# Four graph layers on eight cores: another order until the Euler steps, other PSUM banks, loads from two engines, and the last residual added in PSUM

## The chip, the cores and the metric

The kernel is one program for the 8 cores of one Trainium2 chip. The batch is split over the cores: each core computes 2 of the 16 batch elements from its own slice of `x` and the whole adjacency matrix, and the cores exchange nothing. Time is device microseconds (us) of the slowest core. Each core has five instruction streams that run beside each other and meet only through semaphores: TensorE (PE, matrix products into the eight PSUM banks), VectorE (DVE), ScalarE (ACT), GpSimd (POOL) and SyncE (SP, which here only issues transfers).

## What is computed

`x` is (16, 512, 128), `adj` (512, 512) with equal nonzero entries in a row. Cut to what matters, the reference is:

```python
x = layernorm(x + L0(x))      # h = relu(conv(x, w1)); h = relu(conv(h, w2)); (x + h) * 0.5
                              # conv(x, w) = x @ w_loop + adj @ (x @ w_neigh) + b
x = layernorm(x + L1(x))      # h = x @ fc.T + b; 8 times:
                              # h += dt * (sigmoid(alpha) * 0.5 * (adj @ h - h) + h @ w_eff - h + x0)
x = layernorm(x + L2(x))      # adaptive = softmax(relu(node_vec1 @ node_vec2)); row sums of adj and
                              # adaptive scale x; the seven scaled copies @ W + b
x = layernorm(x + L3(x))      # 256 edges (src, dst): attention over 4 heads among each src's edges,
                              # weighted sum of values scattered to src, @ W_out.T
```

Layernorm is over the last axis (128 channels), without weights. `w_eff` is `w * clip(d, 0, 1) @ w.T`.

## The kernel before

The program is written by hand, engine by engine. The table `ORDER` (line 33) lists for each engine its steps in the order in which they run; a step is a small function of the same name under that engine's block, and a number behind its name says for which node block, batch element, half or layer it runs. Each step waits for exactly what it needs (`wait_ge` on a count of another engine's finished operations, looked up by name) and raises its own engine's count. Nothing schedules the steps at run time: what stands earlier in the table runs earlier, and an instruction that waits holds everything behind it on its engine.

Nodes lie on the 128 partitions in four blocks (`NB = 4`), the two batch elements side by side, so a block of an activation is 128x256. A float32 operand of a product is split into a high part in the reduced format fp32r and a low remainder, and a product is the sum of three terms (high by high, high by low, low by high; `three`). So every activation that enters PE passes ACT (the high copy, names ending in `H`) and then DVE or POOL (the subtraction for the low part, names ending in `L`). The adjacency is scaled by its row maxima (DVE step `r`), cast to `b_hi` (`bh`), transposed on PE (`bt`, `L1218`) and copied by ACT to `BTH`.

The stages up to the eight Euler steps, with their step names:

- Loads, all issued by SP (line 348), first `xT0`, then three adjacency blocks. `xT0` holds the first layer's weights and the transposed `x` of the first batch element (row name `x_pack`), `adj0` to `adj3` are the four blocks of rows.
- First convolution: PE's `loop` and `z` make products with the weights, `n1hi` (`L1235`), `n1mid` and `n1lo` the products with the transposed adjacency. DVE and ACT add and split the result, half by half (`h1`, `hlo`; `L813`, `L625`, `L818`).
- Second convolution: `pair2` on PE, `z2` on ACT and DVE (`L826`, and the loop part at `L829`), `neigh2` on PE (`L1288` for high, `L1302` for low parts) and on DVE (`L876` and `L881`).
- First layernorm by halves: `stats`, `chain`, `norm` on DVE, `rstd` (logarithm and exponential, `L689` and `L692`) and two of four blocks of `norm` on ACT, `shift` (`L855`) on DVE, the normalization at `L868`.
- Beside these, the matrices of the eight Euler steps are folded into powers of one 128x128 matrix (`v`, `pw0` to `pw2`), into the columns `VC` and `SV` (`vc` on ACT, `sv` on PE and ACT, a chain from `sv.6` down to `sv.0`), and into the factors `Q` (`q.0` to `q.4` on PE, copies on ACT, low parts on POOL at `L423`).
- The normalized `X` is transposed (`t1.0`, `t1.1`; `L1319`), split (`TH`, `TL`), and multiplied by the factors (`g.0.0`, `g.0.1`; `L1339`). ACT's `init` copies the result to `gH` and `g`, DVE forms `gL`, and the first Euler step `hi.7` begins.

The logits of the second graph layer are one product of `nv_r` with itself by quarters of the partitions. `nv_r` is split by ACT (`nv`) and by POOL's step `nv` (`L495`), three subtractions, issued after POOL's `q.2`.

At places PE is given dummy products (`awake`, `L1130`), whose result nobody reads. `AWAKE` names for each group a PSUM bank and what it waits for. The groups used in the first stages are `awake.0` (128x128 by `ones`, bank 0), `awake.6` (the same operands, bank 0, waiting for ACT's copy `bt.0` of that bank) and `awake.1`.

At the end PE's `scatter` (`L1525`) sums the weighted edge values into one bank per node block. DVE's `scatter` adds `X` (`L1090`) and stores `F`; `stats` (`L839`), `chain`, `rstd` and `norm` follow in three groups: blocks 0 and 1, block 2, block 3. ACT normalizes the first group (`L701`), DVE the other two, and SP issues three stores.

The tables that give the banks are `Q_BANK`, `SV_BANK` and `AWAKE`; `SCALAR_CHUNKS` says which 128x128 pieces ACT normalizes, and `GROUPS` how the blocks are grouped in a layernorm. The lines that issue the loads are:

```python
for what in ("xT0", "adj0", "adj1", "adj2", "xT1", "adj3", "w", "w2", "x", "nv", "ends", "l2", "l3"):
    dst, src = loads[what]
    sync.dma_start(dst, src).then_inc(loaded[what], 16)
```

## Time and profile before

| what | us |
| --- | --- |
| median of 3 runs (136.1 to 136.7) | 136.29 |
| profiled execution | 137.02 |
| its span, slowest core (the cores span 132.7 to 135.2) | 135.2 |
| outside the span | 1.82 |
| PE busy (815 matrix products) | 118.0 (87%) |
| DVE busy | 99.3 (73%) |
| ACT busy | 69.1 (51%) |
| POOL busy | 56.5 (42%) |

The span goes from a core's first to its last instruction. PE's ends are modelled. A line such as `L1130` is a line of the kernel before; where a helper issues the instruction (`L516` is ACT's `copy`, `L1108` PE's `products`) the operands tell the steps apart. The chain of waits is the work that ended last, followed back from the last instruction. The brackets at a row's end give the time for which the engine did nothing ahead of it, and the arrow what released it. The granted clock is the share of full speed (2.4 GHz) that TensorE was given.

### The profile page before, as it was taken

What the parts mean: (1) busy time and instruction counts of PE and PEld (TensorE: products, weight loads), DVE (VectorE), ACT (ScalarE), POOL (GpSimd) and SP (SyncE); (2) the same over time, 40 slices, a digit from 0 to 9 for tenths busy, and PEclk for the clock granted to TensorE, in tenths of its full rate; (3) what the DMA queues carried; (4) which work ended last, traced back from release to release, by engine and by line L of the source; (5) the groups of instructions that cost most, each with busy time, mean ns of one, the idle gap of its engine ahead of it and who ended that gap; (6) DMA issues with size and microseconds to landing.
All of it is one profiled execution on the core that took longest, in us unless ns stands there. A gap on an engine that the chain in (4) does not pass through costs nothing.

```text
span 135.2 us, 2504 instructions; the slowest of 8 cores (132.7 to 135.2 us)
## 1 busy us (share of the span) xinstructions
PE 118.0 (87%) x815; PEld 105.8 (78%) x815; DVE 99.3 (73%) x304; ACT 69.1 (51%) x196; POOL 56.5 (42%) x83
## 2 busy tenths in 40 slices
...
GB/s 133 153 292 320 276 11 5 0 2 7 0 0 0 5 0 0 7 0 0 7 0 0 95 65 0 0 0 5 0 2 0 7 0 0 0 0 0 0 0 155
DMA packets 2478, 5.23 MB, mean 39 GB/s; under 512 B 288, under 2 KB 928, under 8 KB 2464
## 3 DMA queue, kind: packets, MB, share of 16 engines
q1 hardware_dynamic: 2304, 4.53, 12.1%
...
q8 instruction: 8, 0.13, 0.4%
q14 instruction: 6, 0.05, 0.1%
HBM read 4.53 MB, written 0.52 MB: 37 GB/s over the span
## 4 chain that ended last, share of the span: by engine, by line
PE 70%; ACT 10%; DVE 9%; DMA 5%; issue 4%; SPq 1%; DVEq 0%
PE ps L1108 16%; PE ps L1288 13%; PE ps L1302 13%; PE ps L1339 9%; PE ps L1130 8%; DMA adj_sb<-in_adj 5%; PE ps L1434 3%; PE ps L1422 2%; ACT TH L516 2%; DVE X L868 2%; ACT X L701 2%; PE ps L1525 1%; ACT b_hi L516 1%; PE ps L1218 1%; DVE F L1090 1%
## 5 line engine op out<-in xcount | busy, mean ns | idle before, releaser
L431 POOL TENSOR_TENSOR gL<-g,gH 128x256 fp32r<-128x256 f32 x21 | 16.2, 801 | 16.7 <-ACT gH L516 16.6
L1288 PE MATMUL ps<-gH,BTH 128*128 128x256 f32 x128 | 17.0, 286 | 0.0
L1302 PE MATMUL ps<-gL,BTH 128*128 128x256 f32 x128 | 16.7, 283 | 0.0
L516 ACT ACTIVATE gH<-g 128x256 fp32r<-128x256 f32 x28 | 10.9, 415 | 10.2 <-DVE g L908 9.6
L1302 PEld LDWEIGHTS ps<-gL,BTH 128*128 128x128 f32 x128 | 16.0, 191 | 0.1
L1288 PEld LDWEIGHTS ps<-gH,BTH 128*128 128x128 f32 x128 | 15.9, 190 | 0.1
L908 DVE SCALAR_TENSOR_TENSOR g<-ps,cols,addend 128x256 f32<-128x256 f32 x28 | 12.1, 479 | 3.8 <-PE ps L1302 3.4
L902 DVE SCALAR_TENSOR_TENSOR addend<-g,cols,ps 128x256 f32<-128x256 f32 x32 | 13.1, 469 | 0.0
L1130 PE MATMUL ps<-BTH 128*128 128x512 f32 x47 | 12.5, 400 | 0.0
L1339 PE MATMUL ps<-QH,TH 128*128 128x256 f32 (+1 forms) x40 | 11.2, 280 | 0.5 <-ACT SV L516 0.5
L1339 PE MATMUL ps<-QL,TH 128*128 128x256 f32 (+1 forms) x40 | 11.1, 279 | 0.0
L1339 PE MATMUL ps<-QH,TL 128*128 128x256 f32 (+1 forms) x40 | 11.1, 278 | 0.0
L1130 PE MATMUL ps<-ones 128*128 128x128 f32 x38 | 7.3, 373 | 3.2 <-POOL ones L375 1.8
L423 POOL TENSOR_TENSOR QL<-Q,QH 128x256 fp32r<-128x256 f32 (+1 forms) x5 | 3.4, 680 | 15.1 <-ACT Q L516 15.1
L1130 PEld LDWEIGHTS ps<-BTH 128*128 128x128 f32 x47 | 8.5, 188 | 1.5
L1130 PEld LDWEIGHTS ps<-ones 128*128 128x128 f32 x38 | 6.8, 278 | 3.5 <-POOL ones L375 1.8
L777 DVE TENSOR_REDUCE cols<-adj_sb 128x1 f32<-128x512 f32 x4 | 2.7, 683 | 7.5 <-DMA adj_sb<-in_adj 7.5
L1339 PEld LDWEIGHTS ps<-QH,TH 128*128 128x128 f32 x40 | 7.6, 189 | 0.7 <-POOL nv_r L495 0.6
L1339 PEld LDWEIGHTS ps<-QL,TH 128*128 128x128 f32 x40 | 7.6, 189 | 0.1
L1339 PEld LDWEIGHTS ps<-QH,TL 128*128 128x128 f32 x40 | 7.6, 189 | 0.0
L689 ACT ACTIVATE logs<-moments,cols 128x4 f32<-128x4 f32 (+1 forms) x10 | 2.9, 292 | 7.0 <-DVE moments L847 7.0
L915 DVE TENSOR_TENSOR gL<-g,gH 128x256 fp32r<-128x256 f32 x7 | 5.7, 810 | 0.7 <-ACT gH L516 0.2
...
## 6 DMA issues: line engine op xcount, KB each, us to landing
adj_sb<-in_adj SPq DMA_DIRECT2D x4, 256.0 KB, 6.9
...
x_pack<-in_x_pack SPq DMA_DIRECT2D x1, 256.0 KB, 7.1
w_pack<-in_w_pack SPq DMA_DIRECT2D x1, 256.0 KB, 8.6
out_x<-X SPq DMA_DIRECT2D x1, 256.0 KB, 2.4
```

Source lines behind the costliest of these rows:

```text
L423: G.tensor_tensor(QL[:, 2 * j:2 * j + n_q, :], Q[j % 2][:, 0:n_q, :], raw(QH[:, 2 * j:2 * j + n_q, :]), ALU.subtract).then_inc(pool_done, 1)
L431: G.tensor_tensor(gL[new][:, a], g[new][:, a], raw(gH[new][:, a]), ALU.subtract).then_inc(pool_done, 1)
L516: return A.activation(out_, in_, ACT.Copy, **more)
L902: done(V.scalar_tensor_tensor(addend[:, a], g[(EULER_STEPS - 1 - s) % 2][:, a], c_neg[:, a:a + 1], two_q(a)[:, s % 2], ALU.mult, ALU.add))
L908: done(V.scalar_tensor_tensor(flat(to[:, a]), wide(a), c_r[:, a:a + 1], flat(addend[:, a]), ALU.mult, ALU.add))
L915: done(V.tensor_tensor(gL[new][:, VECTOR_LOW], g[new][:, VECTOR_LOW], raw(gH[new][:, VECTOR_LOW]), ALU.subtract))
L1108: last = T.matmul(out_, lhs_t, rhs, start=first and i == 0, stop=i == len(terms) - 1)
L1130: T.matmul(ps[:, bank, 0:operands[1].shape[1]], *operands, start=True, stop=True)
L1288: T.matmul(wide(a), BTH[:, m, block_of(a)], z[:, m], start=m == 0 and a % 2 == 0, stop=False, skip_group_check=True)
L1302: last = T.matmul(wide(a), BTH[:, m, block_of(a)], zl[:, m], start=False, stop=a % 2 == 1 and m == NB - 1, skip_group_check=True)
L1339: last = T.matmul(two_q(a)[:, 0:n, b, :], lhs_t, rhs, start=b == 0 and i == 0, stop=b == GB - 1 and i == 2, skip_group_check=True)
L1434: return T.matmul(ps[:, 4 + b, :], part[:, m, b, :], ends_hot[:, m, :, :], start=start, stop=stop)
```

## The change

- **Loads.** ACT issues `adj0`, `xT1` and `adj3` before its first table load. SP issues `xT0 adj1 adj2 w w2 x nv ends l2 l3`.
- **Order until the Euler steps.** All four lists change. On PE, `awake.6.3` is gone and `awake.0` comes three times (13, 2 and 1 products) with its bank changed from 0 to 3; `v` goes ahead of `n1mid`; `sv`, `q` and `pw2` are spread anew around `neigh2`, `t1` and `g`. On ACT, `rdiag` is cut into one step a block, and the `vc` copies move later. On DVE, `own.1` moves behind the first halves of `h1`.
- **Banks.** `q.1` and `q.2` move to banks 6 and 1, `sv.2` and `sv.3` to bank 0, `pw0` and `pw1` to bank 4. The waits that guard the banks change with them: `q.0` waits for `own.1`, `q.1` for the second convolution's loop part, `q.2` and `sv.4` for sums of `neigh2`.
- **Logits' low half.** POOL's step `nv` moves from behind `q.2` to before `q.0`. It waits for `neg_n` and for DVE's last low half of `h1` (`h1_lo.1.1`).
- **Two swaps on POOL.** `w2` goes ahead of `fc`, `s1` ahead of `split3.0`.
- **The residual at the end.** A new PE step `base` multiplies an identity in fp32r by the high and low parts of `x` that are already in `gH[0]` and `gL[0]`, into the banks into which `scatter` then adds. DVE's step `scatter` is gone. Statistics and normalization of the last layer read PSUM (`normed`).
- **The last layernorm.** It has two groups (blocks 0 and 1, blocks 2 and 3). ACT normalizes block 0 of the first and block 2 of the second, DVE blocks 1 and 3. SP stores blocks 0 and 1 together and block 3; ACT stores block 2.

The diff, cut to its core. The tables of `ORDER` are shown below by the order in which the instructions stand.

```diff
-    "tensor": """awake.0.16 loop.0 z.0 bt.0 bt.1 awake.6.3 bt.2 z.1 bt.3 loop.1 n1hi.0 rrow chk n1hi.1 n1mid n1low v n1lo.0
+    "tensor": """awake.0.13 loop.0 z.0 bt.0 bt.1 awake.0.2 z.1 bt.2 awake.0.1 bt.3 loop.1 n1hi.0 rrow n1hi.1 chk v n1mid
...
+        def normed(i, a, b):
+
+            if i == 3:
+                return ps[:, SCATTER_BANK[a], block_of(b)]
+            return (X if i == 0 else F)[:, a, b, :]
...
-        Q_BANK = (5, 4, 7, 3, 3)
-
-        SV_BANK = (0, 0, 0, 6, 6, 4, 4)
+        Q_BANK = (5, 6, 1, 3, 3)
+
+        SV_BANK = (0, 0, 0, 0, 0, 4, 4)
...
-                         (2, 2): (), (3, 0): (0, 1, 2, 3), (3, 1): (), (3, 2): ()}
-
-        GROUPS = (((0, 1), (2, 3)),) * 2 + (((0, 1), (2,), (3,)),) * 2
+                         (2, 2): (), (3, 0): (0, 1), (3, 1): (4, 5)}
+
+        GROUPS = ((0, 1), (2, 3)), ((0, 1), (2, 3)), ((0, 1), (2,), (3,)), ((0, 1), (2, 3))
...
-        AWAKE = ((0, "ones", 0), (2, "loop2", NB - 1), (4, "t.0", NB - 1), (3, "t2_lo.1", 1), (1, "l2_s.3", 0),
-                 (1, "shares", 0), (0, "bt.0", 0), (0, "conv2.1", 1))
+        AWAKE = ((3, "ones", 0), (2, "loop2", NB - 1), (4, "t.0", NB - 1), (3, "t2_lo.1", 1), (1, "l2_s.3", 0),
+                 (4, "mix", 1), (0, "bt.0", 0), (0, "conv2.1", 1))
...
-            for what in ("xT0", "adj0", "adj1", "adj2", "xT1", "adj3", "w", "w2", "x", "nv", "ends", "l2", "l3"):
+            for what in ("xT0", "adj1", "adj2", "w", "w2", "x", "nv", "ends", "l2", "l3"):
...
-                gp.wait_ge(pool_done, pool["q_lo.2", 0])
+                gp.wait_ge(pool_done, pool["neg_n", 0])
+                gp.wait_ge(dve_done, dve[f"h1_lo.{GB - 1}.1", 0])
                 for rows_of, i in ((slice(64, 128), 0), (slice(32, 64), 1), (slice(96, 128), 1)):
                     ins = G.tensor_tensor(nv_r[rows_of, i, :], nv[rows_of, i, :], raw(nv_r[rows_of, i, :]), ALU.subtract)
...
+            for what in ("adj0", "xT1", "adj3"):
+                dst, src = loads[what]
+                ac.dma_start(dst, src).then_inc(loaded[what], 16)
             A.preload_act_table_set("natural_log_exp_and_others")
...
-            def rdiag():
+            def rdiag(a):
...
+            def store():
+
+                normalized(ac, 3, 2)
+                ac.dma_start(out[:, 2:3], X[:, 2:3]).then_inc(y_stored, 16)
...
-            def scatter(h):
-                for a in (2 * h, 2 * h + 1):
-                    dv.wait_ge(pe_done, pe["scatter", a])
-                    done(V.tensor_tensor(flat(F[:, a]), ps[:, SCATTER_BANK[a], 0:W], flat(X[:, a]), ALU.add))
...
                 if j == 0:
-                    pt.wait_ge(act_done, act["v4", 0])
+                    pt.wait_ge(dve_done, dve["own.1", 0])
                 elif j == 1:
-                    pt.wait_ge(dve_done, dve["own.0", 0])
+                    pt.wait_ge(dve_done, dve["loop2", NB - 1])
                 elif j == 2:
-                    pt.wait_ge(act_done, act["vc.8", 0])
+                    pt.wait_ge(dve_done, dve["conv2.1", 1])
...
-                if j == 0 and h == 1:
-                    pt.wait_ge(act_done, act["sv.3", 0])
+                if j == 0:
+                    pt.wait_ge(act_done, act[("sv.5", "vc.8")[h], 0])
+                    if h == 1:
+                        pt.wait_ge(act_done, act["q.1", 0])
...
+            def base(a):
...
+                for i, part in enumerate((gH[0], gL[0])):
+                    T.matmul(ps[:, SCATTER_BANK[a], 0:W], ident_r[:, :], part[:, a], start=i == 0, stop=False)
...
-                                            start=i == 0 and e == 0, stop=i == 1 and e == EB - 1)
+                                            start=False, stop=i == 1 and e == EB - 1)
```

POOL, from the folded matrices' first factors to the first copies of the attention vector. `QL` belongs to `q.0` to `q.2`, `nv_r` is the logits' low half. Before:

```order
L409 TENSOR_SCALAR FCN<-w_pack,cols 128x128
L413 TENSOR_TENSOR w2L<-w_pack,w2H 128x256
L418 TENSOR_TENSOR neg_n<-ident,power 128x128
L423 TENSOR_TENSOR QL<-Q,QH 128x256 x3
L495 TENSOR_TENSOR nv_r<-nv,nv_r 64x512
L495 TENSOR_TENSOR nv_r<-nv,nv_r 32x512 x2
L449 COPY a_pad<-w_pack 32x1 x4
```

In the kernel after the change the same stretch of POOL reads:

```order
L422 TENSOR_TENSOR w2L<-w_pack,w2H 128x256
L418 TENSOR_SCALAR FCN<-w_pack,cols 128x128
L427 TENSOR_TENSOR neg_n<-ident,power 128x128
L505 TENSOR_TENSOR nv_r<-nv,nv_r 64x512
L505 TENSOR_TENSOR nv_r<-nv,nv_r 32x512 x2
L458 COPY a_pad<-w_pack 32x1 x4
L432 TENSOR_TENSOR QL<-Q,QH 128x256 x3
```

The three `nv_r` subtractions and the four small copies have moved ahead of the three `QL`.

PE, from the products with `z2L` (the low terms of `neigh2`) to the first transposes of the normalized `X`. The one with `power` is `pw2`, `FCN` and `CENTRE` are `q`, `neg_n` is `sv`, `BTH 128x512` are dummies. Before:

```order
L1302 MATMUL ps<-z2L,BTH 128x256 x16
L1108 MATMUL ps<-VC,dt_diag 128x128
L1108 MATMUL ps<-SV,neg_n 128x128
L1108 MATMUL ps<-power 128x512
L1108 MATMUL ps<-VC,FCN 128x128
L1108 MATMUL ps<-SV,CENTRE 128x128
...
L1130 MATMUL ps<-BTH 128x512 x2
L1319 MATMUL ps<-ident,X 128x128 x4
```

Left out are eight more products of 128x128 (the rest of `q.1`, `sv.3` and `q.2`). The same stretch of PE after the change:

```order
L1311 MATMUL ps<-z2L,BTH 128x256 x16
L1118 MATMUL ps<-ident,FCN 128x128
L1118 MATMUL ps<-VC,FCN 128x128
L1118 MATMUL ps<-dt_diag,CENTRE 128x128
L1118 MATMUL ps<-power 128x512
L1118 MATMUL ps<-VC,dt_diag 128x128
L1118 MATMUL ps<-SV,neg_n 128x128
L1140 MATMUL ps<-BTH 128x512
L1328 MATMUL ps<-ident,X 128x128 x4
```

Between the two, twelve products of 128x128, one of 128x512 and two dummies have become five, one and one.

ACT, from its last normalization of the first half to `init` (`gH`, `g`). `TH` is the split of the second transposes. Before:

```order
L701 ACTIVATE X<-X,shift,rstds 128x128 x2
L516 ACTIVATE SV<-ps 128x128
L516 ACTIVATE TH<-ps 128x2x128 x2
L516 ACTIVATE SV<-ps 128x128
L516 ACTIVATE gH<-ps 128x256
L516 ACTIVATE g<-ps 128x256
```

After the change ACT has, from the same transposes on:

```order
L529 ACTIVATE TH<-ps 128x2x128 x2
L529 ACTIVATE SV<-ps 128x128
L529 ACTIVATE VC<-ps 128x128 x2
L529 ACTIVATE QH<-ps 128x256
L529 ACTIVATE Q<-ps 128x256
L529 ACTIVATE SV<-ps 128x128 x2
L529 ACTIVATE gH<-ps 128x256
L529 ACTIVATE g<-ps 128x256
```

Seven copies now stand between `TH` and `gH`, where one stood; the last `SV` is the copy of `sv.0`, which PE makes behind `g.0.1`.

## Rows read from the trace of the kernel before

**Rows 1.** Cores: us from first to last instruction, mean granted TensorE clock.

```profile
core 0: 132.7 us, clock 0.982
...
core 2: 135.2 us, clock 0.977
```

**Rows 2.** Timeline, core 2, early: start, us, what, [idle before <-releaser].

```profile
1.76 5.85 PE L1130 MATMUL ps<-ones 128*128 128x128 f32 x32 [1.76 <-POOL ones L375]
...
3.85 0.42 ACT L516 ACTIVATE w1H<-x_pack 128x256 fp32r<-128x256 f32 x1 [1.83 <-DMA x_pack<-in_x_pack]
...
8.56 0.69 DVE L777 TENSOR_REDUCE cols<-adj_sb 128x1 f32<-128x512 f32 x1 [2.30 <-DMA adj_sb<-in_adj]
...
12.57 1.44 PE L1130 MATMUL ps<-ones 128*128 128x128 f32 x6 [1.47 <-ACT BTH L516]
...
18.02 1.20 PE L1235 MATMUL ps<-BTH,z1H 128*128 128x512 f32 x4
```

**Rows 3.** Timeline, core 0, the same dummies and first product.

```profile
11.50 0.94 PE L1130 MATMUL ps<-ones 128*128 128x128 f32 x6 [1.40 <-ACT BTH L516]
...
15.31 1.20 PE L1235 MATMUL ps<-BTH,z1H 128*128 128x512 f32 x4
```

**Rows 4.** Timeline, core 4, the same dummies.

```profile
11.71 1.65 PE L1130 MATMUL ps<-ones 128*128 128x128 f32 x6 [1.46 <-ACT BTH L516]
```

**Rows 5.** Windows, core 2: PE, PEld, DVE, ACT, POOL busy, PEclk, DMA, GB/s.

```profile
13.00:14.00 1.00, 1.00 (x6) 1.00 (x6) 1.00 (x2) 0.01 (x1) 0.82 (x1) 0.50 0.94 274
```

**Rows 6.** Timeline, core 2, 27 to 45 us.

```profile
27.95 0.42 DVE L818 SCALAR_TENSOR_TENSOR h1L<-h,h1H 128x256 fp32r<-128x256 f32 x1 [1.57 <-ACT h1H L625]
...
30.75 1.66 DVE L826 SCALAR_TENSOR_TENSOR z2L<-ps,cols,z2H 128x256 fp32r<-128x256 f32 x4 [0.74 <-ACT z2H L516]
...
33.95 0.88 DVE L876 SCALAR_TENSOR_TENSOR F<-ps,cols,F 128x256 f32<-128x256 f32 x2
...
39.51 0.60 PE L1319 MATMUL ps<-ident,X 128*128 128x128 f32 x4
...
43.87 0.63 PE L1319 MATMUL ps<-ident,X 128*128 128x128 f32 x4 [0.79 <-DVE X L868]
```

**Rows 7.** Chain of waits, core 2, in time order: start, us, what.

```profile
34.87 2.21 PE ps L1108 x14
...
47.06 1.90 PE ps L1288 x16
```

**Rows 8.** Timeline, core 2, POOL and DVE from 40.9 to 44 us.

```profile
40.99 1.28 POOL L495 TENSOR_TENSOR nv_r<-nv,nv_r 64x512 fp32r<-64x512 f32 x1
...
41.33 0.97 DVE L855 SCALAR_TENSOR_TENSOR shift<-moments,rstds 128x4 f32<-128x4 f32 x1 [0.22 <-ACT rstds L692]
...
42.35 1.33 POOL L495 TENSOR_TENSOR nv_r<-nv,nv_r 32x512 fp32r<-32x512 f32 x1
...
42.48 1.29 DVE L868 TENSOR_SCALAR X<-X,moments,rstds 128x128 f32<-128x128 f32 x1
```

**Rows 9.** Timeline, core 2, the end.

```profile
127.07 0.76 DVE L1090 TENSOR_TENSOR F<-ps,X 128x256 f32<-128x256 f32 x2 [1.09 <-PE ps L1525]
...
129.69 1.65 ACT L701 ACTIVATE X<-F,shift,rstds 128x128 f32<-128x128 f32 x4 [0.23 <-DVE shift L855]
...
131.80 1.12 DVE L868 TENSOR_SCALAR X<-F,moments,rstds 128x128 f32<-128x128 f32 x4 [1.08 <-ACT rstds L692]
```

**Rows 10.** Timeline, core 2, first two copies of ACT's init.

```profile
45.16 0.38 ACT L516 ACTIVATE gH<-ps 128x256 fp32r<-128x256 f32 x1
...
45.42 0.39 ACT L516 ACTIVATE g<-ps 128x256 f32<-128x256 f32 x1
```

**Rows 11.** Groups by form, DVE: busy us, mean ns of one | idle before.

```profile
L935 DVE SCALAR_TENSOR_TENSOR w_sum<-ps,w_sum 128x128 f32<-128x128 f32 x1 | 0.3, 292 | 0.0
L936 DVE SCALAR_TENSOR_TENSOR w_sum<-l_pack,w_sum 128x128 f32<-128x128 f32 x1 | 0.3, 291 | 0.0
```

**Rows 12.** DMA issues, core 3: count, KB each, median us to landing.

```profile
adj_sb<-in_adj SPq DMA_DIRECT2D x1, 256.0 KB, 5.3
```

More of the change, by code:

```diff
@@ L33 @@
 ORDER = {
-    "tensor": """awake.0.16 loop.0 z.0 bt.0 bt.1 awake.6.3 bt.2 z.1 bt.3 loop.1 n1hi.0 rrow chk n1hi.1 n1mid n1low v n1lo.0
-        n1lo.1 pw0 pair2.0 sv.6 pw1 pair2.1 sv.5 q.0 neigh2 sv.4 pw2 q.1 sv.3 q.2 awake.1.2 t1.0 sv.2 sv.1 g.0.0
-        t1.1 sv.0 g.0.1 hi.7 soft.0 g.1.0 lo.7 g.1.1 hi.6 lo.6 q.3 hi.5 soft.1 g.2.0 lo.5 g.2.1 hi.4 edges lo.4 q.4
-        turn hi.3 g.3.0 lo.3 g.3.1 hi.2 lo.2 weights hi.1 g.4.0 lo.1 g.4.1 picked hi.0 lo.0 awake.2.15 t2.0 l2.0
-        t2.1 l2.1 l2.2 l2.3 awake.3.16 score0 gather0 awake.4.2 gather qv.0 score qv.1 awake.4.6 spread turnsum
-        awake.3.3 share awake.5.1 wout awake.5.2 scatter""",
```

108 lines of the change are left out of this document (62 added, 46 removed).

## The prediction

> **What bounds the kernel now.** I read the cores first [rows 1]: the profiled core spans 135.2 us, the quickest 132.7. Their timelines differ only until PE starts the first product with the transposed adjacency (`n1hi.0`): 18.02 us on core 2 [rows 2], 15.31 on core 0 [rows 3]; from there both take 117.2 to 117.4. So the metric is the early stage of the unluckiest core plus a common rest. The profiled execution took 137.02 us, 1.82 outside its span; the median of the runs is 136.29, so a usual run has a slowest core 0.73 luckier than this one. I sum against 137.02 and compare the result with 136.29.
>
> Second, the early timeline. DVE's maxima wait for adjacency rows (8.56), and PE waits for `BTH` because the dummies `awake.6.3` write the bank that ACT is reading [rows 2]. PE stood idle 1.47 us there on core 2 and 1.46 on core 4 [rows 2, 4], and on these two alone the granted clock then was 0.50, the lower of the two levels (1.2 GHz) [rows 5]; with 1.40 idle core 0 kept the full 2.4 GHz [rows 3].
>
> Third, the middle. The chain leaves PE: DVE's last `h1L` ends at 28.37, `z2L` starts at 30.75, DVE then works without a gap to the first `F` of `neigh2` (33.95), PE gets its transposes at 39.51 and 43.87 [rows 6], and the first of the eight steps runs 47.06 to 48.96 [rows 7]. Fourth, within that, POOL and DVE exclude each other [rows 8]. From 49 to 94 us PE has no gaps, and the table leaves that part alone. Fifth, the end: DVE adds, takes statistics, ACT normalizes four blocks, DVE the other four [rows 9].
>
> **The change, part by part.**
>
> *Start.* The two load queues run together. `xT0` landed at 3.85 alone; with `adj0` beside it I take 4.4. ACT and POOL need 2.5 us to `TL`, so PE's first product can start at 6.9; thirteen dummies are over by then (16 took 5.85 from 1.76, so 13 take 4.75, ending at 6.5) [rows 2]. Its two groups and `bt.0` last to 9.4 (2.1 and 0.44, as before). `adj1` keeps about its landing, 8.0 (8.54 before); maximum and scaling take 1.07 + 0.75, so `bt.1` runs at 9.9. From there PE has no wait left: 0.44, two dummies 0.45, `z.1` 1.3, `bt.2` 0.44, dummy 0.22, `bt.3` 0.44 end at 13.2; ACT's copy 0.6. `n1hi.0` at 13.9, 14.2 for the worst core, against 18.02: **-3.8** (bounds 13.4 and 15.0). The stall and with it the clock's fall go. Next late is PE itself.
>
> *To the last `h1L`.* Before, 28.37 - 18.02 = 10.35. `n1low`'s register read now has `v` and `n1mid` around it (0.6 us less), the second half of `h1` waits for no `SV` copy (0.4 less): 9.3, **-1.05**. `own.1` moves behind `h1` and costs 0.4 of what it could have been.
>
> *Moved low half of the logits.* It is three POOL subtractions of 1.28, 1.33 and 1.27 us. Before, the shift [128x4] waited 0.94 behind the first and the second normalization 1.2 behind the second; uncontended they take 0.04 and 0.3 [rows 8]. Now POOL starts them at the end of `h1L`, exactly when DVE begins `alpha` and `order`, eight small instructions on SBUF that took 1.7 us (28.30 to 30.00); queued behind them on DVE are `z2L`, `loop2` and all of `neigh2`, 3.2 us after which PE's transposes wait. If only an instruction with two SBUF tensors is held, as the shift was, three of the eight are: 1.65 us lost. If each single step (the normalization was one) is held too, the eight last as long as POOL's three, 4.2, and 0.95 more: 3.45 lost. Below nothing is excluded, since these eight meet no POOL work today. At 42.3 two DVE instructions passed at one hand-over; by that row I take 2.7.
> The rows show these two kinds of instruction held. The Trainium skill, "SBUF — State Buffer", section "SBUF: two separate sides", says the shared port pair is locked for a whole instruction against DVE work in a two-port mode or with two SBUF inputs. By it the sum would use 3.45 and come to 135.95; by the shift's row alone 1.65 and 134.15.
>
> DVE could start `z2L` 0.68 earlier than before, as ACT's `z2` is put ahead of `triple`: 5.58 becomes 4.9 + 2.7, **+2.0**.
>
> *From `neigh2` to the transposes.* 39.51 - 33.95 = 5.56. ACT no longer has four `VC` copies and `q.1` ahead of its logarithm; the shift still waits for `neigh2.1`: **-0.4**. But what filled PE shrinks. After the z2 products it did `sv.4 pw2 q.1 sv.3` (2.21, 14 records [rows 7]) and then `q.2` and two dummies; now `q.0 pw2 sv.5` and one dummy, 2.25 us in a hole of over 4. PE idles 2 us or more ahead of `t1.0`, longer than the idle after which the clock was 0.50 on cores 2 and 4. At the lower level `t1.0 sv.4 q.1`, 1.75 us on the path, doubles: +1.7 if the fall meets them, 0 if not. No row lies nearer to either; I take the half, **+0.85**.
>
> *`t1.0` to `t1.1`.* 4.36 before, with 1.7 of lock in it. Now ACT takes `q.1` ahead of the second deviation: PE 0.44 + 0.43 + 0.88, ACT 0.7 + 0.5, shift and port 0.35, normalization 0.88 = 4.2: **-0.15**.
>
> *`t1.1` to the end of the first high half.* 48.96 - 43.87 = 5.09. PE now has 0.44 + `sv.2` 0.43 + `q.2` 0.86 + `sv.1` 0.43 + `g.0.1` 1.4 + `sv.0` 0.43, and waits 0.25: 4.25. ACT's `init` stands behind its copy of `sv.0`, which PE makes only after `g.0.1`; before, `init` started at 45.16, under `g.0.1`. Its eight copies follow each other by 0.27 (start of the first pair 45.16, 45.42 [rows 10]), and the fourth block's high part is ready 2.0 us after the first starts; 0.3 + 2.0 + 0.46 for the last products make 7.0: **+1.9** (bounds 1.0, if PE's `sv` chain waits less, and 2.2).
>
> *End.* `base` adds eight PE products of 0.11 us, four under DVE's `mix`, four under ACT's `wout`, in place of two dummies: 0 to 0.3, I take 0.15. DVE loses its additions (0.76 ahead of the first statistics). From PE's result at 127.07: statistics 0.78 and 0.32, logarithm and root 0.55 under the second statistics, shift at 129.0; ACT two blocks 0.85 instead of four (1.65), second root, shift, two blocks on each engine, end 131.6 against 132.92 [rows 9]: -1.3. With PE's part **-1.15** (bounds -0.7, -1.5). The last store is as long.
> Statistics straight from PSUM are not in the trace; the nearest pair is the same operation with a PSUM and an SBUF source, 292 and 291 ns [rows 11]. I add nothing. The Trainium skill, "VectorE: DVE Perf Modes", section on the TRN2 errata, has 62 cycles more for a PSUM source: an estimate from that page is 0.065 us on each of ten instructions, and the end would gain 0.5 instead of 1.15.
>
> Sum: -3.8 - 1.05 + 2.0 - 0.4 + 0.85 - 0.15 + 1.9 - 1.15 = -1.8. **135.2 us**, 0.8% under the median. Its own range is 133.7 to 136.4.
>
> **Rivals.**
> *The lock does not bite* (0.15). For it: the DVE instructions are tiny, and POOL may start late. Against: the shift was as tiny. 135.2 - 2.7 = 132.5.
> *Lock and clock in full* (0.18). For: the slowest of eight cores counts, and some core will meet the fall. 135.2 + 0.75 + 0.85 = 136.8, no change.
> *Slower: the two queues starve `xT0`* (0.19). Both queues share the same engines, and on every one `adj0` or `adj1` can be the late one: `adj0` took 5.3 us to land on core 3, at 6.5 [rows 12], because transfers paused. If `xT0` is now the one caught, landing at 6.3, the first product is at 8.8 and the dummies are over 2.3 us before. The estimate above has slack up to 7.35, so 1.45 are lost, and 3.1 if the clock falls too; take 2.5: 137.7. It decides from a first product at about 8.5. Against: three cores had `xT0` by 3.85 and the others by 4.53.
> *The change does not do what it says* (0.04): the waits are only renamed, 136.3.
>
> **How the numbers follow.** Forecast 0.44, of which two thirds lie under 135.6. The measurement can tell 0.5%, so faster is below 135.6, slower above 137.0. Faster: 0.29 + 0.15 + 0.02 = 0.46. Slower: 0.17 from the starved queue, 0.05 from lock and clock, 0.03 of the forecast's tail: 0.25. Same: the rest, 0.29. The range 132.7 to 137.7 leaves out under 2 in 10.
>
> **What would show it.** On the slowest core: `n1hi.0` near 14; no clock of 0.50 before it; DVE's `alpha` and `order` stretched from 1.7 to over 4 us beside POOL's `nv_r` and `z2L` about 4.4 us behind `h1L`; a PE gap of 2 us ahead of the first transposes, with or without a 0.50 clock; `gH` starting after `g.0.1`; 4.5 us from the scatter to the last X instead of 5.85. A first product later than 8 us, an `order` of under 2.5 us, or cores that again differ by 2.5 us in the early stage would make the forecast wrong.

## The result: 5.8 us slower, and the profile after

The changed kernel takes 142.32 us (median of 4 runs, 141.28 to 143.17) against 136.50 of the kernel before in the same session: the ratio is 1.043, 95% interval 1.038 to 1.048. The forecast was 135.2, with a range up to 137.7. The profiled execution took 141.28 us, its slowest core spans 139.5, and that is what I compare with the profiled 137.02 and 135.2 of before. The ratios here leave out executions in which one die is over 1% longer than the other at a lower clock, and those over 1.5% above the fastest of their kernel; the medians keep them.

The cores again first, as in [rows 1]. Columns: span, mean granted clock.

```profile
core 1: 139.0 us, clock 0.953
...
core 6: 133.4 us, clock 0.990
core 7: 139.5 us, clock 0.953
```

They differ by 6.1 us, where before they differed by 2.5, and the two slowest here have the lowest clock. The early timeline of core 7 answers to [rows 2] and [rows 5] of before (start us, us, engine, line, what), and behind it one window of a microsecond, with the granted clock third from the right:

```profile
7.00 0.42 ACT L529 ACTIVATE w1H<-x_pack 128x256 fp32r<-128x256 f32 x1 [3.58 <-DMA x_pack<-in_x_pack]
9.59 0.47 PE L1118 MATMUL ps<-TH,w1H 128*128 128x512 f32 x1 [2.20 <-POOL TL L412]
...
19.51 1.20 PE L1244 MATMUL ps<-BTH,z1H 128*128 128x512 f32 x4
```

```profile
12.00:13.00 1.00, 1.00 (x6) 1.00 (x6) 0.90 (x4) 0.00 (x0) 1.00 (x1) 0.50 1.15 352
```

`xT0` is there at 7.0 instead of 3.85. The thirteen dummies end at 7.4, PE idles 2.20 us, and from 10.3 to 17 the granted clock is 0.50. `n1hi.0` starts at 19.51, where the forecast had 14.2 and the kernel before 18.02. Core 0 of the same run had `xT0` at 5.42, idled 0.35 and reached `n1hi.0` at 15.08:

```profile
5.42 0.42 ACT L529 ACTIVATE w1H<-x_pack 128x256 fp32r<-128x256 f32 x1 [2.00 <-DMA x_pack<-in_x_pack]
8.02 0.47 PE L1118 MATMUL ps<-TH,w1H 128*128 128x512 f32 x1 [0.35 <-POOL TL L412]
15.08 1.19 PE L1244 MATMUL ps<-BTH,z1H 128*128 128x512 f32 x4
```

The middle of core 7 (timeline, then one window; answers to [rows 6] and [rows 8]):

```profile
27.51 0.76 DVE L833 SCALAR_TENSOR_TENSOR h1L<-h,h1H 128x256 fp32r<-128x256 f32 x2 [0.15 <-ACT h1H L636]
28.44 4.03 POOL L505 TENSOR_TENSOR nv_r<-nv,nv_r 64x512 fp32r<-64x512 f32 x3 [3.89 <-DVE h1L L833]
28.60 1.14 DVE L942 TENSOR_SCALAR cols<-cols 128x4 f32<-128x4 f32 x1
29.97 1.15 DVE L973 CAST ends_col<-ends_pack 128x4 f32<-128x4 int32 x1
31.35 1.41 DVE L975 SCALAR_TENSOR_TENSOR key_row<-ends_row,node_row 128x256 f32<-128x256 f32 x1
32.87 1.66 DVE L841 SCALAR_TENSOR_TENSOR z2L<-ps,cols,z2H 128x256 fp32r<-128x256 f32 x4
40.77 0.99 PE L1328 MATMUL ps<-ident,X 128*128 128x128 f32 x4 [2.45 <-DVE X L883]
```

```profile
42.00:43.00 1.00, 1.00 (x6) 1.00 (x6) 0.48 (x2) 0.53 (x3) 0.00 (x0) 0.50 0.00 0
```

POOL's three subtractions each catch one of DVE's small instructions. They take 1.14, 1.15 and 1.41 us; the same three in the kernel before (timeline, core 2):

```profile
28.71 0.17 DVE L927 TENSOR_SCALAR cols<-cols 128x4 f32<-128x4 f32 x1
29.11 0.17 DVE L958 CAST ends_col<-ends_pack 128x4 f32<-128x4 int32 x1
29.51 0.42 DVE L960 SCALAR_TENSOR_TENSOR key_row<-ends_row,node_row 128x256 f32<-128x256 f32 x1
```

All eight last 4.65 us (28.19 to 32.84) where they lasted 1.70. `z2L` starts 4.60 us behind the end of `h1L` (2.38 before). PE then idles 2.45 us ahead of `t1.0`, and the clock is 0.50 from 41.3 to 44.5, in the products behind it. Last, `init` (timeline; the four `gH` and `g` of [rows 10]):

```profile
51.00 0.28 ACT L529 ACTIVATE SV<-ps 128x128 f32<-128x128 f32 x1 [1.48 <-PE ps L1118]
51.17 0.38 ACT L529 ACTIVATE gH<-ps 128x256 fp32r<-128x256 f32 x1
51.60 2.48 PE L1297 MATMUL ps<-gH,BTH 128*128 128x256 f32 x16 [0.64 <-ACT gH L529]
```

ACT waits 1.48 us for PE's `sv.0`, copies it from 51.00 on, and only behind it, at 51.17, comes the first `gH`. And the end (timeline; answers to [rows 9]). The scatter is over at 133.41, the last normalization starts at 136.14 and 136.25:

```profile
136.14 0.73 DVE L883 TENSOR_SCALAR X<-ps,moments,rstds 128x128 f32<-128x128 f32 x2
136.25 0.81 ACT L711 ACTIVATE X<-ps,shift,rstds 128x128 f32<-128x128 f32 x2 [0.23 <-DVE shift L871]
```

The whole difference, slowest core against slowest core (us; the spans are known to 0.1):

| stretch | before | after | moved | forecast |
| --- | --- | --- | --- | --- |
| to the start of `n1hi.0` | 18.02 | 19.51 | +1.49 | -3.8 |
| to the end of the last `h1L` | 10.35 | 8.76 | -1.59 | -1.05 |
| to the start of `z2L` | 2.38 | 4.60 | +2.22 | +2.0 |
| to the first transposes | 8.76 | 7.90 | -0.86 | -0.4 |
| to the second transposes | 4.36 | 5.70 | +1.34 | +0.7 |
| to the end of `hi.7` | 5.09 | 7.61 | +2.52 | +1.9 |
| to the end of the scatter | 78.78 | 79.33 | +0.55 | 0.15 |
| to the end | 7.46 | 6.09 | -1.37 | -1.3 |

The sum is +4.30. One row is off by 5.3 us and decides the result. The others add up to 0.8 more than their forecast; singly they are off by up to 0.6, some each way. The clock's half-share (0.85) stands in the fifth row. The other three executions were longer than the profiled one, with slowest cores of 140.4 to 141.4.

### The profile page after: what moved, and what is told of

It reads as the page before. It is cut to its first block, busy times and chain, and to the rows that moved or that the text cites. A ratio compares the mean times of both kernels' runs of the same rounds, so it can differ in the third digit from the quotient of the medians.

```text
span 139.5 us, 2510 instructions; the slowest of 8 cores (133.4 to 139.5 us)
## 1 busy us (share of the span) xinstructions
PE 121.6 (87%) x814; PEld 109.0 (78%) x814; DVE 99.9 (72%) x301; ACT 68.8 (49%) x194; POOL 56.2 (40%) x84
## 4 chain that ended last, share of the span: by engine, by line
PE 72%; DVE 10%; ACT 7%; DMA 4%; issue 3%; POOL 1%; DVEq 0%
PE ps L1118 19%; PE ps L1297 11%; PE ps L1311 11%; PE ps L1350 9%; PE ps L1140 7%; DMA x_pack<-in_x_pack 4%; PE ps L1445 3%; PE ps L1433 2%; PE ps L1328 2%; PE ps L1226 2%; DVE stats L855 2%; PE ps L1244 2%; DVE z2L L841 1%; ACT z2H L529 1%; DVE X L896 1%
## 5 line engine op out<-in xcount | busy, mean ns | idle before, releaser
L1350 PE MATMUL ps<-QH,TH 128*128 128x256 f32 (+1 forms) x40 | 11.5, 286 | 0.0
L1140 PE MATMUL ps<-BTH 128*128 128x512 f32 x44 | 11.4, 395 | 0.0
L432 POOL TENSOR_TENSOR QL<-Q,QH 128x256 fp32r<-128x256 f32 (+1 forms) x5 | 3.4, 679 | 15.2 <-ACT Q L529 15.2
L1140 PEld LDWEIGHTS ps<-BTH 128*128 128x128 f32 x44 | 8.0, 188 | 1.4
L529 ACT ACTIVATE TH<-ps 128x256 fp32r<-128x256 f32 x12 | 4.1, 382 | 3.7 <-PE ps L1445 1.9
## 6 DMA issues: line engine op xcount, KB each, us to landing
nv<-in_nv_pack SPq DMA_DIRECT2D x1, 512.0 KB, 10.6
```

The source lines that it names most:

```text
L432: G.tensor_tensor(QL[:, 2 * j:2 * j + n_q, :], Q[j % 2][:, 0:n_q, :], raw(QH[:, 2 * j:2 * j + n_q, :]), ALU.subtract).then_inc(pool_done, 1)
L529: return A.activation(out_, in_, ACT.Copy, **more)
L1140: T.matmul(ps[:, bank, 0:operands[1].shape[1]], *operands, start=True, stop=True)
L1350: last = T.matmul(two_q(a)[:, 0:n, b, :], lhs_t, rhs, start=b == 0 and i == 0, stop=b == GB - 1 and i == 2, skip_group_check=True)
```

## The experiments

### The loads: one queue or two

Theory A: two queues let other loads move beside `xT0`, so it lands late, and PE's idle time then brings the lower clock. Rival B: the new order and banks are slow. The first pair takes the split away from the changed kernel, and puts it alone into the kernel before.

```diff
 # e1_one_queue, on the changed kernel
-            for what in ("xT0", "adj1", "adj2", "w", "w2", "x", "nv", "ends", "l2", "l3"):
+            for what in ("xT0", "adj0", "adj1", "adj2", "xT1", "adj3", "w", "w2", "x", "nv", "ends", "l2", "l3"):
...
-            for what in ("adj0", "xT1", "adj3"):
-                dst, src = loads[what]
-                ac.dma_start(dst, src).then_inc(loaded[what], 16)
 # e2_two_queues_alone: the opposite edit, on the kernel before
```

> The changed kernel with all loads issued by SP again, in the order of the kernel before. Theory A (the two load queues share the engines, so xT0 gives up bandwidth to adj0 and adj1, lands at 5.3 to 7.6 instead of 3.8 to 4.5, and PE idles into the lower clock): ACT's w1H starts at 3.8 to 4.5 on every core, no granted clock of 0.50 before 18 us, n1hi.0 at 15 to 16, and 137.3 us, 0.6% above before, since the middle keeps its 2.8 us of loss. Rival B (the new order and banks of the early stage are what costs): n1hi.0 stays near 19 on some cores and the time stays at 141 to 142.

> The kernel before with one edit: ACT issues adj0, xT1 and adj3, SP the rest. Theory A: w1H starts at 5.3 to 7.6, n1hi.0 moves from 18.0 to 20 to 21 on the slowest core, the time rises by 2 to 4 us to 139 to 140.5. Rival B: within 0.5% of before, 136.5.

e1: 137.24 us (ratio 1.008, 1.003 to 1.013). `n1hi.0` starts between 14.78 and 15.21 on all eight cores. e2: 142.07 us (four runs, 141.16 to 144.76), as slow as the whole change. The timelines of the slowest core of each, e1 first (its core 2), then e2 (its core 4):

```profile
3.87 0.42 ACT L526 ACTIVATE w1H<-x_pack 128x256 fp32r<-128x256 f32 x1 [1.86 <-DMA x_pack<-in_x_pack]
...
15.07 1.21 PE L1241 MATMUL ps<-BTH,z1H 128*128 128x512 f32 x4
```

```profile
7.78 0.42 ACT L519 ACTIVATE w1H<-x_pack 128x256 fp32r<-128x256 f32 x1 [4.36 <-DMA x_pack<-in_x_pack]
...
22.37 1.20 PE L1238 MATMUL ps<-BTH,z1H 128*128 128x512 f32 x4
```

Rival B falls. The early order is a gain once the loads come from one queue: `n1hi.0` at 14.78 to 15.21 on the eight cores against 15.31 to 18.02, and no core has a clock of 0.50 before 18 us. From `n1hi.0` to the start of `hi.7` e2 takes 28.7 to 28.9 us like the kernel before, so the split costs nothing in that stretch. What `xT0` does on the eight cores falls into two groups: 4.7 to 5.1 and 7.1 to 7.8 in e2.

How much of it is the clock? Seven more dummies keep PE busy until about 9 us:

```diff
 # e3_more_dummies, on the changed kernel
-    "tensor": """awake.0.13 loop.0 z.0
+    "tensor": """awake.0.20 loop.0 z.0
```

> The changed kernel with 20 instead of 13 dummies at the start, so that PE has work until about 9 us. If the clock's fall is what makes the late xT0 dear: no 0.50 before 18 us on any core, n1hi.0 near 17.5 on the cores that stood at 19 to 19.5, and 140 us against 142. If lateness alone is the price: n1hi.0 stays at 19 or more and the time at 142.

e3: 139.19 us (four runs; ratio 1.021, 1.012 to 1.030). Core 0 had `xT0` at 7.79, later than core 7 of the changed kernel, and yet:

```profile
7.79 0.42 ACT L529 ACTIVATE w1H<-x_pack 128x256 fp32r<-128x256 f32 x1 [4.37 <-DMA x_pack<-in_x_pack]
10.39 0.48 PE L1118 MATMUL ps<-TH,w1H 128*128 128x512 f32 x1 [1.32 <-POOL TL L412]
17.44 0.73 PE L1244 MATMUL ps<-BTH,z1H 128*128 128x512 f32 x2
```

Three cores that idled 1.30 to 1.41 us kept the full clock and reached `n1hi.0` 9.65 us behind `w1H`; core 7 of the changed kernel needed 12.5. Core 2 of the changed kernel kept it too, after 1.80 us of idle time, and needed 9.63. One core of e3, idle for 2.67 us, still fell to 0.50. So of the split's price about 3 us are the clock (12.5 less 9.65, and 142.32 less 139.19), and the rest is lateness.

Then the question what makes `xT0` late. e11 and e12 are built on the one-queue kernel with a later `order` (e5, below: 134.47 us).

```diff
 # e11_after_table, on e5
             A.preload_act_table_set("natural_log_exp_and_others")
+            for what in ("adj0", "xT1", "adj3"):
+                dst, src = loads[what]
+                ac.dma_start(dst, src).then_inc(loaded[what], 16)
 # e12_not_adj0, on e5: the same three lines ahead of the table load, with
+            for what in ("xT1", "adj3"):
```

> The run with the late order, with the loads issued by two engines again, but ACT's three behind its table load, so that xT0 has a start of 1.3 us. Theory A (bandwidth is shared among what is in flight): xT0 is mostly through when adj0 comes, w1H starts at 4.0 to 5.5, n1hi.0 at 14.5 to 16, 134 to 135.5 us. Rival: any second queue delays the first, however late it starts: w1H at 5.3 to 7.6 again, n1hi.0 up to 19, 138 us or more.

> The run with the late order, with ACT issuing only xT1 and adj3 ahead of its table load, and adj0 back behind xT0 on SP. Theory A: any transfer that starts together with xT0 takes from it, so w1H starts at 4.7 to 7.5, n1hi.0 reaches 17 or more on some core, 137 to 139 us. Rival (it is adj0 and adj1, the same matrix that all eight cores read at once, that holds xT0 up): w1H at 3.8 to 4.9, 134.5 us.

e11 did not make its condition. ACT's first load was issued at 0.76 us, 0.03 behind `xT0`, though it stands behind the table load (timeline, core 1):

```profile
0.72 1.28 ACT L523 ACT_TABLE_LOAD   x1 [0.72 <-PEq L1616]
0.73 0.38 SPq L357 DMA_DIRECT2D x_pack<-in_x_pack  x1
0.76 0.39 ACTq L526 DMA_DIRECT2D adj_sb<-in_adj  x1
```

It is a second look at the split as it was: a median of 138.44 us (twelve runs, 136.16 to 146.14) against 134.47 for its base. The ratios are 1.009 (1.004 to 1.014) and 0.988, but the first rests on five of the twelve runs, all under 138. e12: 139.51 us (137.6 to 140.7, four runs) against 134.47, `xT0` at up to 6.96 and `n1hi.0` at up to 19.44. So it need not be `adj0`; `xT1` in flight beside `xT0` does the same.

The last pair parts the queue from the bytes. e13 keeps two engines but lets ACT issue only when `xT0` is there; e14 keeps one engine but puts `adj0` ahead of `xT0`.

```diff
 # e13_fetch_later, on e5
-    "scalar": """w1 xt.0 bh.0
+    "scalar": """w1 xt.0 fetch bh.0
+            def fetch():
+                arrived(ac, "xT0")
+                for what in ("xT1", "adj3"):
+                    dst, src = loads[what]
+                    ac.dma_start(dst, src).then_inc(loaded[what], 16)
 # e14_adj0_first, on e5
-            for what in ("xT0", "adj0", "adj1", "adj2", "xT1", "adj3", "w", "w2", "x", "nv", "ends", "l2", "l3"):
+            for what in ("adj0", "xT0", "adj1", "adj2", "xT1", "adj3", "w", "w2", "x", "nv", "ends", "l2", "l3"):
```

> The run with the late order (one queue, 134.47 us), but xT1 and adj3 are issued by ACT, and only behind ACT's copies of xT0, so that nothing is in flight beside xT0 except what SP queued behind it. Theory A (what is late is xT0, and it is late because of what is in flight beside it): w1H at 3.8 to 5.1 on every core as with one queue, no 0.50 before 18 us, 134 to 135.5 us, though two engines issue loads. Rival (a second queue costs whenever it is used, by what it does to adj1 and adj2): n1hi.0 up to 17 or more, over 136.5 us.

> The run with the late order (one queue), with adj0 issued ahead of xT0. Theory A in bytes: some 0.95 MB had moved when xT0 was there in the changed kernel, 0.6 to 0.7 MB with one queue and xT0 first; here xT0 is there when its own 0.38 MB and adj0's 0.25 MB are through, with what runs ahead of them 0.7 to 0.9 MB: w1H at 4.7 to 7, n1hi.0 up to 16 to 19, 136 to 138 us. Rival (it is the second queue and not the bytes ahead of xT0): w1H under 5.1, 134.5 us.

e14: 138.58 us (137.94 to 140.06, four runs). One queue, and the same spread: `xT0` at 4.57 and 4.65 on two cores, 5.5 to 5.7 on two, 6.8 to 7.4 on four. The second queue is not needed for it. Core 3 first and then core 0, each by its timeline and by half-microsecond windows (GB/s last):

```profile
4.57 0.42 ACT L526 ACTIVATE w1H<-x_pack 128x256 fp32r<-128x256 f32 x1 [2.56 <-DMA x_pack<-in_x_pack]
```

```profile
4.00:4.50 0.50, 0.50 (x5) 0.50 (x4) 0.43 (x3) 0.00 (x0) 0.00 (x0) 1.00 1.28 45
4.50:5.00 0.50, 0.50 (x6) 0.50 (x6) 0.16 (x1) 0.43 (x2) 0.00 (x0) 1.00 0.00 0
```

```profile
7.11 0.42 ACT L526 ACTIVATE w1H<-x_pack 128x256 fp32r<-128x256 f32 x1 [5.10 <-DMA x_pack<-in_x_pack]
```

```profile
5.00:5.50 0.50, 0.50 (x4) 0.50 (x4) 0.00 (x0) 0.00 (x0) 0.00 (x0) 1.00 0.32 33
```

Both cores show a stretch in which hardly a byte moves, 4.0 to 5.0 on the one and about 5.0 to 5.5 on the other. On core 3 `xT0` is through by then, on core 0 it is not, and lands 1.6 us behind the end of that stretch. In the changed kernel, summed over half-microsecond windows, 0.94 MB had moved on core 7 by 7.0 and 1.01 MB on core 0 by 5.5, against 0.58 MB by 4.0 on core 2 of the kernel before: `xT0` is 0.38 MB of that in each case. So theory A holds in this form: `xT0` is later by what moves ahead of it or beside it.

The pause is only part of the difference between the cores. Core 7 of the changed kernel moved 0.32 MB by 4.0 us where core 0 moved 0.55 MB, and its slowest half microsecond behind that (5.0 to 5.5) still had 105 GB/s, a dip and not a stop. That the pause itself adds the 1.5 to 2 us between the two groups is read from such windows and forced by no run. Why transfers pause or slow down there, and why one core is further on by then than another, no run here shows.

e13: 142.69 us (ratio 1.048). `xT0` came at 3.92 to 5.85, under 5.1 on six cores of eight as theory A has it, but my time was wrong by 8 us. The timeline of its core 7 and its load of `xT1` (KB, us from issue to landing):

```profile
3.93 0.41 ACTq L716 DMA_DIRECT2D x_pack<-in_x_pack  x1
14.51 0.63 ACT L526 ACTIVATE TH<-x_pack 128x512 fp32r<-128x512 f32 x1 [7.08 <-DMA x_pack<-in_x_pack]
```

```profile
x_pack<-in_x_pack ACTq DMA_DIRECT2D x1, 256.0 KB, 10.6
```

A load issued at 3.93 took 10.6 us for 256 KB: all seven loads that SP had issued before it landed first, the last of them `x` (issued at 3.51, landed at 12.63). I had looked at what is in flight beside `xT0`, and not at what `xT1` meets. The rival named in that expectation (a second queue costs whenever it is used) has the sign right, but the row that shows the price is `xT1`'s own landing. SP's `x` took 9.1 us as well, so what e13 shows is the price of issuing `xT1` late, behind `w`, `w2` and `x`; it does not tell whether the second engine adds to it.

The Trainium skill says in "DMA: Bandwidth & Descriptors", section "Issuing engines are not separate DMA queues", that loads from any issuing engine end on the same 16 DMA engines and interleave, and that a second issuer saves only issue time. The trace agrees: what the split saves is SP's 0.4 us for each issue. The whole split, with what the later `xT0` brings about, costs 142.07 against 136.25.

### POOL's subtractions beside alpha and order

Theory C: POOL's instructions hold DVE's. The base is e1 (137.24), and `z2L` starts 4.61 us behind `h1L` there. Either side can be moved away.

```diff
 # e5_order_late, on e1
-        hlo.1.0 hlo.1.1 alpha order z2 neigh2.0 ... t1.0 norm.0.1 t1.1 rank.0 init
+        hlo.1.0 hlo.1.1 z2 neigh2.0 ... t1.0 norm.0.1 t1.1 alpha order rank.0 init
 # e8_low_half_back, on e1
-    "gpsimd": """... negn nv apad q.0 q.1 q.2 g.7
+    "gpsimd": """... negn q.0 q.1 q.2 nv apad g.7
-                gp.wait_ge(pool_done, pool["neg_n", 0])
-                gp.wait_ge(dve_done, dve[f"h1_lo.{GB - 1}.1", 0])
+                gp.wait_ge(pool_done, pool["q_lo.2", 0])
```

> Loads from SP alone as in the run with one queue (137.24 us, its z2L starting 4.6 us behind the last h1L), and DVE's alpha and order moved behind t1.1, where DVE has nothing to do. Theory C (POOL's three subtractions hold the eight small DVE instructions): z2L about 1.9 us behind the last h1L, n1hi.0 to hi.7 shorter by 2.5 us, 134.8 us. Rival D (POOL holds whatever DVE does beside it, z2L too, which has a PSUM and an SBUF source): the lock moves onto z2L, under 1 us gained, over 136.3.

> The run with one queue, with POOL's low half of the logits back behind q.2. Theory C: alpha and order take 1.7 us again and z2L starts 1.9 to 2.4 us behind the last h1L (4.6 before); where q.0 to q.2 now end, the three subtractions fall on the second shift and normalization or on rank and init, which costs up to 1.3 us: 135.3 to 136.2 us. Rival: the late z2L comes from ACT's order and not from POOL, 137.2 us.

e5: 134.47 us, ratio 0.988 (0.983 to 0.992). e8: 135.12 us, ratio 0.994 (0.991 to 0.997). In both `z2L` starts 2.2 us behind `h1L`, and `n1hi.0` to `hi.7` takes 28.4 us on all eight cores, against 30.6 to 32.1 in e1. The timeline of core 4 of e5:

```profile
23.43 4.03 POOL L505 TENSOR_TENSOR nv_r<-nv,nv_r 64x512 fp32r<-64x512 f32 x3 [3.89 <-DVE h1L L830]
25.43 1.66 DVE L838 SCALAR_TENSOR_TENSOR z2L<-ps,cols,z2H 128x256 fp32r<-128x256 f32 x4 [2.17 <-ACT z2H L526]
```

Theory C stands and rival D falls: `z2L`, whose first source is in PSUM, took its usual 1.66 us with POOL subtracting throughout. Taking the lock away gives back 2.4 us (4.61 less 2.2), and not the whole 2.95 by which the eight instructions were longer: without them `z2L` waits for ACT's `z2H`, until 2.17 us behind `h1L`. In the changed kernel the lock caught a TENSOR_SCALAR and a CAST, which read one tensor, and an instruction with two. The Trainium skill, "SBUF — State Buffer", section "SBUF: two separate sides", names two-port modes and two SBUF inputs as what meets POOL's lock, for the whole instruction; `z2L` takes one of its two tensors from PSUM. By that rule the trace agrees. It does not agree with the 3.45 that I had drawn from it: one DVE instruction is held per POOL instruction, and at each hand-over one more passes behind it (`L943` of 0.16 us, `L974` of 0.28, `L976` of 0.16).

e8 cost 0.4 us of it again later (from the end of `hi.7` to the end of the scatter 79.73 instead of 79.32, core 4 of each), so e5 is the better of the two. Both took the idle time ahead of `t1.0` down to 1.65 us, and no core fell to 0.50 there; that is part of the 2.8 us by which e5 beats e1.

### The idle time ahead of the first transposes

```diff
 # e6_awake, on e1
-        ... sv.5 awake.1.1 t1.0
+        ... sv.5 awake.1.9 t1.0
```

> The run with one queue, with nine dummies of 128x512 instead of one ahead of t1.0. Theory E (PE's idle time of 2.4 us there brings the lower clock on some cores, and with it the 1.3 to 1.5 us by which their n1hi.0 to hi.7 is longer): no granted clock of 0.50 on any core between 36 and 42 us, n1hi.0 to hi.7 30.6 us on all eight, 135.9 us. Rival: the spread has another cause, then 30.6 and 31.9 both stay and the time stays at 137.2; dummies that run into t1.0 would add up to 0.4.

In e1 five of eight cores had 31.8 to 32.1 us from `n1hi.0` to the start of `hi.7` and a clock of 0.50 at 37 to 39; in e6 all eight have 30.6 and none that clock (window 37 to 38, core 2 of each, e1 first):

```profile
37.00:38.00 1.00, 1.00 (x6) 1.00 (x6) 0.99 (x6) 0.57 (x2) 0.00 (x0) 0.50 0.00 0
```

```profile
37.00:38.00 1.00, 1.00 (x12) 1.00 (x11) 0.72 (x3) 0.71 (x3) 0.00 (x0) 1.00 0.00 0
```

Theory E stands on the stretch. The time hardly moved: 136.86 us (ratio 1.004) against 137.24 (1.008), where 135.9 was expected. Four of the eight cores now had a clock of 0.50 at 122 to 126, which no core of e1 had, and were 1.6 us longer there (80.9 instead of 79.3 from the end of `hi.7` to the end of the scatter).

### The copy ahead of init

```diff
 # e7_sv0_first, on e1
-        sv.2 q.2 sv.1 g.0.1 sv.0 hi.7
+        sv.2 sv.1 q.2 sv.0 g.0.1 hi.7
 # and on ACT: sv.2 vc.7 sv.1 vc.8 q.2 sv.0 init
```

> The run with one queue, with sv.1 and sv.0 put ahead of g.0.1 on PE and their copies ahead of init on ACT. Theory F (init waits for a copy that PE only makes possible behind g.0.1): the first gH starts 0.9 us earlier against the end of g.0.0, the record of hi.7 is 2.1 us long again instead of 2.48, and 136.2 us. Rival: g.0.1 now waits for ACT's copies in the chain sv.2 to sv.0, 0.4 to 0.8 us each, and the time stays at 137.2 or rises.

```profile
44.54 0.28 ACT L526 ACTIVATE SV<-ps 128x128 f32<-128x128 f32 x1
44.70 0.41 ACT L526 ACTIVATE gH<-ps 128x256 fp32r<-128x256 f32 x1
...
45.66 2.06 PE L1294 MATMUL ps<-gH,BTH 128*128 128x256 f32 x16
```

`gH` now starts under `g.0.1`, and `hi.7` takes 2.06 again instead of 2.48. From the second transposes to the end of `hi.7` it is 7.07 us against 7.57 in e1 (the cores without a fall of the clock). So theory F holds, at 0.50 us, not the 0.9 to 1.9 I had given it. The rest of that stretch's length is PE's own work, `sv` and `q.2`, that was moved into it: in e7 PE waits there for 0.46 us only, as long as in the kernel before. 136.71 us, ratio 1.004 (1.000 to 1.008), is not told apart from e1.

### The end alone

> The kernel before with only the end of the change: base products instead of DVE's additions, statistics and normalization from PSUM, two groups, three stores of which ACT issues one. Prediction's term: 1.15 us less (bounds 0.7 and 1.5), 135.3 us. Rival (62 cycles more for every DVE instruction with a PSUM source): 0.5 less, 136.0. If the new products on PE cost more than the 0.15 taken, the first seen in the trace is a later scatter.

e4 is the kernel before with `base`, `normed`, the two groups and the three stores, and nothing else. 134.56 us, ratio 0.987 (0.979 to 0.995). On its core 0 the scatter ends at 126.42 and the span at 132.6, 6.18 us later, against 7.46 before: 1.28 less. From the end of `hi.7` to the scatter it is 78.95 against 78.78, the new products' 0.17. The forecast's 1.15 and 0.15 hold by the trace; the ratio's interval, 0.5 to 2.1% less, is too wide to tell them from the 0.5 us of the rival. What PSUM costs as a source, by groups of DVE's instructions at the end of the kernel before and of the changed one (count, busy us, mean ns):

```profile
L839 DVE BATCH_NORM_STATS2 stats<-F 128x6 f32<-128x128 f32 x8 | 1.7, 280 | 0.0
...
L868 DVE TENSOR_SCALAR X<-F,moments,rstds 128x128 f32<-128x128 f32 x4 | 1.1, 343 | 1.1 <-ACT rstds L692 1.1
```

```profile
L855 DVE BATCH_NORM_STATS2 stats<-ps 128x6 f32<-128x128 f32 x8 | 1.7, 281 | 1.1 <-PE ps L1553 1.1
L883 DVE TENSOR_SCALAR X<-ps,moments,rstds 128x128 f32<-128x128 f32 x4 | 1.4, 402 | 0.0
```

The statistics take 281 ns where they took 280. The normalizations take 402 instead of 343: 384 to 411 one by one, against 340 to 346. The Trainium skill, "VectorE: DVE Perf Modes", section on the TRN2 errata, has 62 cycles more, by the prediction's estimate 65 ns on each; with 59 ns the normalizations agree and the statistics don't, and the end gained 1.28 (e4), not 0.5.

### The repairs together

```diff
 # e9_two_repairs: e5 with the edit of e7
 # e10_late_dummies: e9 with
-    gather qv.0 score qv.1 awake.4.6 spread
+    gather awake.4.2 qv.0 awake.4.2 score qv.1 awake.4.6 spread
```

> Loads from SP alone, alpha and order behind t1.1, and sv.1 and sv.0 ahead of g.0.1 with their copies ahead of init: the repairs for three of the change's costs together. If they add up: n1hi.0 at 14.5 to 15, n1hi.0 to hi.7 28.3 us, the record of hi.7 2.08 instead of 2.48, and 133.9 us against 134.5 with the first two. If alpha and order, now between t1.1 and init on DVE, get in the way of gL: 134.5 or more.

> The same with two dummies of 128x512 ahead of qv.0 and two ahead of score, where PE idles 0.8 and 0.7 us at about 112 and 113.5. One core of the run with the late order fell to a granted clock of 0.50 at 120 to 124 and was 1.7 us longer from hi.7 to scatter, the others not. If those gaps bring the fall: no core longer than the rest, and 133.0 us. Rival: the fall comes by chance of the moment and not from these gaps, then one or two cores in eight stay 1.7 longer and the time is as without them, 133.9; four dummies in the way of work would add up to 0.3.

e9: 133.97 us, ratio 0.981 (0.976 to 0.985); `n1hi.0` to `hi.7` 28.3 us on all cores, `hi.7` 2.06 to 2.08. In that stretch the repairs add up; as times, 133.97 and e5's 134.47 have ratios whose intervals overlap. One thing missed its expectation (`n1hi.0` at 14.5 to 15): on core 3, with one queue, PE idled 1.08 and then 1.32 us, the clock was 0.50 from 11.5 to 15, and `n1hi.0` came at 17.22 (timeline):

```profile
7.37 0.47 PE L1115 MATMUL ps<-TH,w1H 128*128 128x512 f32 x1 [1.08 <-POOL TL L412]
11.38 1.07 PE L1223 MATMUL ps<-ident,b_hi 128*128 128x128 f32 x4 [1.32 <-ACT b_hi L526]
```

So one queue makes the early fall rare (this core alone of the 56 in the profiles of e1 and e5 to e10) and does not end it.

e10: 133.83 us, ratio 0.984 (0.978 to 0.990). PE's gaps at 111 and 113 shrank from 0.80 and 0.69 us to 0.35 and 0.21, and two cores of eight still fell:

```profile
120.00:121.00 1.00, 1.00 (x6) 1.00 (x6) 0.57 (x2) 0.00 (x0) 0.00 (x0) 0.50 0.00 0
```

In e9, with the longer gaps, none of the profiled cores fell there. So those gaps are not what decides; the rival (chance of the moment) stands unrefuted, and its cause stays open. Both kernels beat the kernel before, by 1.9 and 1.6% (1.0 to 2.4% with their intervals), and can't be told apart. They use the change's order, banks and end, without its second load queue.

## Why the prediction was wrong, point by point

- **Start, -3.8: wrong, and the step that failed.** The step said "`xT0` landed at 3.85 alone; with `adj0` beside it I take 4.4". It landed at 5.3 to 7.6. The rows had the warning: transfers pause [rows 12], and `xT0` ended shortly before. I used it for a rival with a chance of 0.19, for one unlucky core, though the slowest of eight counts; five of eight were at 6.1 or later. A smaller miss stands behind it. With `xT0` early again, e1 has `n1hi.0` at 14.8 to 15.2, where I had 14.2 for the worst core. The paragraph said "From there PE has no wait left", but on e1's core 2 ACT's copy of `xT1` waits for that load, `bh.1` stands behind it, and PE waits 1.39 us for `bt.1` (timeline):

```profile
9.56 0.63 ACT L526 ACTIVATE TH<-x_pack 128x512 fp32r<-128x512 f32 x1 [1.90 <-DMA x_pack<-in_x_pack]
10.86 0.66 PE L1223 MATMUL ps<-ident,b_hi 128*128 128x128 f32 x4 [1.39 <-ACT b_hi L526]
```

- **The rival "the two queues starve `xT0`": right in mechanism, mis-sized.** It put `xT0` at 6.3 and the price at 2.5, adding 1.45 of lateness and part of a clock's fall, which it took at 1.65 in full. Measured against the forecast, the stretch was 5.3 longer. With the first product at 9.59 instead of 8.8, the rival's own sum makes the lateness 2.2, and the clock's fall came in full and cost 2.9: `n1hi.0` came 12.5 us behind `w1H`, against 9.65 in e3 without it. The two are 5.1 of the 5.3. That is why the range, which ended at 137.7, did not hold the time.
- **To the last `h1L`, -1.05:** -1.59. **From `neigh2` to the transposes, -0.4:** -0.86 over a stretch that begins at `z2L`. Both right in sign, short by half a microsecond each.
- **The lock, +2.7 and net +2.0:** right; the eight instructions were 2.95 longer, and net it is +2.22. That `z2L` could start 0.68 earlier without the lock was too much: in e5, with nothing ahead of it, it starts 0.2 earlier.
- **The clock ahead of `t1.0`, +0.85 as a half:** the mechanism is right (e6), the slowest core got it in full. It came on four of eight cores here and on five in e1, so for the slowest of eight the full 1.4 was the better term.
- **`init` behind `sv.0`, +1.9:** the stretch measured +2.52, but the named cause is 0.50 of it (e7). The step was right on the sum and wrong on its division.
- **`hi.7` to the scatter:** only 0.15 was forecast there; 0.55 was measured. e4 gives 0.17 of it to `base`. The other 0.4 was not separated by any run.
- **End, -1.15:** right; -1.28 alone (e4) and -1.37 within the change, and 0.17 of it goes to `base`.

Without the second queue the kernel takes 137.24 (e1), 0.8% above before: the term of the start then gives its gain, and the middle takes all of it back. The likeliest case was therefore too low even with the loads as before.
